# A quantised linear layer on one core: weight tiles transposed by VectorE blocks and DMA instead of TensorE

**Profiler page.** One profiled execution on the slowest core, in us unless ns is written; L12 is line 12 of the kernel. 1 busy time (PEld: TensorE's weight loads), 2 busy tenths in 40 slices (PEclk: granted clock), 3 DMA queues, 4 the chain that ended last, 5 costly groups with the idle time before them and its releaser, 6 DMA issues.

```text
span 240.6 us, 2595 instructions
## 1 busy us (share of the span) xinstructions
PE 205.3 (85%) x896; PEld 165.3 (69%) x896; DVE 151.3 (63%) x255; ACT 95.5 (40%) x104; POOL 66.9 (28%) x41
## 2 busy tenths in 40 slices
PE   0770181986699999999999999999999999999993
PEld 0410160765488888888888888888888888888893
DVE  0988876999917855775577557764866488521110
ACT  3659536885416603650464046405530453000000
POOL 1079969899960004000400040004000300000000
PEclk9999997797979999999999999999999999999999
DMA  5990886999100444523004446320044440000455
GB/s 127 225 201 20 211 211 174 238 228 218 30 3 1 87 87 89 111 65 87 3 0 87 87 90 110 97 55 0 4 87 87 87 90 0 0 0 20 96 119 116
DMA packets 47100, 21.96 MB, mean 91 GB/s; under 512 B 37744, under 2 KB 45936, under 8 KB 47088
## 3 DMA queue, kind: packets, MB, share of 16 engines
q1 hardware_dynamic: 44768, 21.51, 40.0%
q10 hardware_dynamic: 2320, 0.30, 0.8%
HBM read 13.41 MB, written 8.39 MB: 91 GB/s over the span
## 4 chain that ended last, share of the span: by engine, by line
PE 73%; POOL 8%; DVE 8%; issue 4%; DMA 3%; ACT 1%; SPq 1%; DVEq 0%; POOLq 0%
PE acc L268 22%; PE acc L270 21%; PE acc L269 21%; POOL xl L614 6%; DVE v L480 3%; DVE osb L462 3%; PE acc L252 2%; DMA un<-in_L_cond_lora_A_dram 2%; PE acc L231 2%; DMA un<-in_L_cond_weight_dram 1%; POOL at L633 1%; PE acc L241 1%; PE acc L240 1%; ACT xh L318 1%; PE acc L284 1%
## 5 line engine op out<-in xcount | busy, mean ns | idle before, releaser
L268 PE MATMUL acc<-xh,wh 128*128 128x512 f32 x248 | 101.4, 409 | 11.3 <-DVE wl L497 7.0
L269 PE MATMUL acc<-xl,wh 128*128 128x512 f32 x248 | 99.1, 399 | 0.0
L270 PE MATMUL acc<-xh,wl 128*128 128x512 f32 x248 | 98.9, 399 | 0.0
L480 DVE COPY_PREDICATED v<-masks,acc 128x512 f32<-128x512 int32 x112 | 74.2, 722 | 1.8 <-ACT masks L327 1.1
L336 ACT ACTIVATE masks<-un,nthr 128x1024 f32<-128x1024 f32 x49 | 55.8, 1152 | 24.9 <-DVE v L480 23.8
L268 PEld LDWEIGHTS acc<-xh,wh 128*128 128x128 f32 x248 | 48.3, 195 | 22.2 <-issue 8.2
L270 PEld LDWEIGHTS acc<-xh,wl 128*128 128x128 f32 x248 | 48.1, 194 | 10.6
L269 PEld LDWEIGHTS acc<-xl,wh 128*128 128x128 f32 x248 | 48.5, 195 | 9.7
L515 DVE STREAM_TRANSPOSE osb<-acc 128x512 f32<-128x512 f32 x31 | 22.2, 715 | 51.8 <-PE acc L270 51.7
L608 POOL TENSOR_TENSOR un<-un,rscale 128x1024 f32<-128x1024 f32 x7 | 13.3, 1899 | 103.9 <-DVE un L470 103.9
L614 POOL TENSOR_TENSOR xl<-osb,xh 128x1024 fp32r<-128x1024 f32 x16 | 37.9, 2388 | 3.9 <-ACT xh L318 3.6
(11 more groups left out here) (58 smaller groups left out, 75.1 us busy)
## 6 DMA issues: line engine op xcount, KB each, us to landing
out_dram<-osb SPq DMA_DIRECT2D x60, 128.0 KB, 2.5
xraw<-in_x_dram SPq DMA_DIRECT2D x44, 128.0 KB, 3.6
un<-in_L_cond_weight_dram SPq DMA_DIRECT2D x32, 128.0 KB, 3.3
osb<-in_x_dram SPq DMA_DIRECT2D x20, 128.0 KB, 3.5
un<-in_L_cond_lora_A_dram SPq DMA_DIRECT2D x2, 256.0 KB, 4.3
v<-in_L_cond_lora_B_dram SPq DMA_DIRECT2D x4, 64.0 KB, 2.6
out_dram<-osb SPq DMA_DIRECT2D x4, 64.0 KB, 2.0
out_dram<-osb ACTq DMA_DIRECT2D x4, 64.0 KB, 2.2
```

The source lines that it names most:

```text
L268: nc.tensor.matmul(acc[:, n % 2, :], wh[:, j % 2, k, :], xh[:, k, toks], start=k == 0, stop=False)
L269: nc.tensor.matmul(acc[:, n % 2, :], wh[:, j % 2, k, :], xl[:, k, toks], start=False, stop=False)
L270: last = nc.tensor.matmul(acc[:, n % 2, :], wl[:, j % 2, k, :], xh[:, k, toks], start=False, stop=k == KT - 1)
L480: nc.vector.copy_predicated(v_half(j, h), m.bitcast(I32), codes[:, k + 1, j, :, h].unsqueeze(2).unsqueeze(3) .to_broadcast([P, NA, KH, Q]) ...
```

**Old kernel.**

| what | value |
|---|---|
| time, median of three runs | 242.35 us (242.22 to 243.75) |
| the profiled execution: time, span | 242.38 us, 240.6 us |
| TensorE busy 72 to 212 us | all of it, at full granted clock |
| VectorE busy 72 to 95, 95 to 118, 118 to 141 us | 15.46, 15.67, 15.68 us |
| GpSimd busy 95 to 118, 118 to 141 us | 2.25, 2.25 us |
| ScalarE busy 95 to 118, 118 to 141 us | 8.84, 9.04 us |
| evacuation by VectorE (L515), mean | 715 ns |
| low-rank addition by VectorE, half a tile (L470), mean | 664 ns |
| scaling by GpSimd (L608), low part of x by GpSimd (L614), mean | 1899, 2388 ns |
| high part of a whole x block by ScalarE (L318), mean | 1047 ns |
| evacuations of tile 1 start (cells 0 to 3) | 79.38, 85.73, 91.17, 97.58 us |

**Computes.**

```python
def _L0_cond_ref(x, weight, scale_log, codebook, lora_A, lora_B):
    lora_delta = lora_B @ lora_A * (LORA_ALPHA / LORA_RANK)      # 32 / 64
    cb = codebook / jnp.clip(jnp.max(jnp.abs(codebook)), 1e-08)  # 8 codes
    scale = jnp.exp(scale_log)                                   # one per row and group of 128
    wg = (weight + lora_delta).reshape(O, I // GROUP, GROUP)     # 1024 x 1024
    normalized = wg / scale
    thresholds = (cb[:-1] + cb[1:]) * 0.5
    idx = jnp.searchsorted(thresholds, normalized, side='left')
    w = cb[idx]                                                  # its value; the rest serves gradients
    w_eff = (w * scale).reshape(O, I) + lora_delta
    return x @ w_eff.T
x = x + _L0_cond_ref(x, ...)                                     # x: 2048 x 1024, float32
```

**Modification.** Tiles 0 to 2 are turned by TensorE as before. For tiles 3 to 7 VectorE transposes the finished tile in its 32x32 blocks into one half of the buffer `xraw`; 16 DMAs on the queue of SyncE move the blocks to their places in the other half, in pieces of 32 floats; ScalarE copies the high part of the whole tile from there, and GpSimd subtracts it for the low part. VectorE, ScalarE and the loads run two tiles ahead of TensorE instead of one, and the order of their work is changed for it.

```diff
@@ -133,6 +136,10 @@
 
         def low_rank_term(j):
             return acc[:, BANK_D + 2 * (j % 2):BANK_D + 2 * (j % 2) + 2, :].rearrange("p n e -> p (n e)")
+
+
+        blocks = xraw[:, 0, :, :].rearrange("p t i -> p (t i)")
+        moved = xraw[:, 1, :, :].rearrange("p t i -> p (t i)")
 
         def x_slot(n):
 
@@ -183,6 +190,18 @@
                     sp.wait_ge(s_xT, n - XRING + 1)
                 for a in range(NA):
                     sp.dma_start(x_slot(n)[Q * a:Q * (a + 1), :, :], xt[n, a]).then_inc(s_x[n % XRING], 16)
+
+            def move_blocks(j):
+
+                sp.wait_ge(s_vT, j - BY_DMA + 1)
+                if j > BY_DMA:
+
+                    sp.wait_ge(s_wl, 2 * j)
+                for q in range(NA):
+                    src = blocks[Q * q:Q * (q + 1), :].rearrange("p (k a b) -> p a k b", k=KT, a=NA)
+                    for a in range(NA):
+                        to = moved[Q * a:Q * (a + 1), :].rearrange("p (k q b) -> p q k b", k=KT, q=NA)
+                        sp.dma_start(to[:, q, :, :], src[:, a, :, :]).then_inc(s_moved, 16)
 
             def store(j, c):
 
@@ -203,12 +222,20 @@
             load_w(2)
             for n in range(10, NX):
                 load_x(n)
+            load_w(3)
             for j in range(1, NJ):
+                stores = j % PAIR == PAIR - 1
+                if stores:
+                    store(j, 0)
+                if j + 3 < NJ:
+                    load_w(j + 3)
+                if stores:
+                    store(j, 1)
+                    store(j, 2)
                 if j + 2 < NJ:
-                    load_w(j + 2)
-                if j % PAIR == PAIR - 1:
-                    for c in range(NC if j < NJ - 1 else NC - 1):
-                        store(j, c)
+                    move_blocks(j + 2)
+                if stores and j < NJ - 1:
+                    store(j, NC - 1)
             for n in range(2):
                 store_last(sp, n, (0, 1))
             for c in range(NC):
@@ -291,12 +318,12 @@
             turn_weight(0, 0)
             for j in range(NJ):
                 for c in range(NC if j < NJ - 1 else NC - 1):
-                    if c == NC - 1 and j + 1 < NJ:
+                    if c == NC - 1 and j + 1 < BY_DMA:
                         turn_weight(j + 1, 0)
                     cell_half(j, c, 0)
                     if j == 0 and c == 0:
                         turn_weight(0, 1)
-                    if c == NC - 1 and j + 1 < NJ:
+                    if c == NC - 1 and j + 1 < BY_DMA:
                         turn_weight(j + 1, 1)
                     cell_half(j, c, 1)
                     if c == 0 and j + 2 < NJ:
@@ -342,6 +369,11 @@
                     act.wait_ge(s_main, NC * (j - 1))
                 nc.scalar.copy(wh[:, j % 2, KH * h:KH * (h + 1), :],
                                acc[:, BANK_W, :].rearrange("p (k o) -> p k o", k=KH)).then_inc(s_wh, 1)
+
+            def moved_hi(j):
+                act.wait_ge(s_moved, 16 * NA * NA * (j - BY_DMA + 1))
+                act.wait_ge(s_main, NC * (j - 1))
+                nc.scalar.copy(wh[:, j % 2, :, :], moved.rearrange("p (k o) -> p k o", k=KT)).then_inc(s_wh, 2)
 
             act.wait_ge(s_b, 16 * NA)
             nc.scalar.copy(bdup, braw.unsqueeze(2).to_broadcast([P, NJ, 2, R])).then_inc(s_b2, 1)
@@ -379,12 +411,24 @@
                 x_hi(7 + k)
             x_hi(NX - 2)
             x_hi(NX - 1)
-            for j in range(1, NJ):
-                for h in range(2):
-                    w_hi(j, h)
+            for h in range(2):
+                w_hi(1, h)
+            for k in range(TH):
+                mask(2, k)
+            for k in range(TH):
+                mask(3, k)
+                if k in (1, 2):
+                    w_hi(2, k - 1)
+            for j in range(2, NJ):
+
+                if j + 2 < NJ:
+                    mask(j + 2, 0)
+                    mask(j + 2, 1)
                 if j + 1 < NJ:
-                    for k in range(TH):
-                        mask(j + 1, k)
+                    moved_hi(j + 1)
+                if j + 2 < NJ:
+                    for k in range(2, TH):
+                        mask(j + 2, k)
             for n in range(2):
                 store_last(act, n, (2, 3))
 
@@ -490,6 +534,15 @@
                     dve.wait_ge(s_sum, 2 * j + h + 1)
                     d = v[:, j % 2, P * j:P * (j + 1)]
                     nc.vector.tensor_tensor(d, d, ident[:, :], ALU.add).then_inc(s_diag, 1)
+
+            def turn_blocks(j):
+                dve.wait_ge(s_sum, 2 * (j + 1))
+                dve.wait_ge(s_diag, j + 1)
+                if j == BY_DMA:
+                    dve.wait_ge(s_xT, NX)
+                else:
+                    dve.wait_ge(s_moved, 16 * NA * NA * (j - BY_DMA))
+                nc.vector.transpose(blocks, v[:, j % 2, :]).then_inc(s_vT, 1)
 
             def w_lo(j, h):
                 dve.wait_ge(s_wh, 2 * j + h + 1)
@@ -563,29 +616,59 @@
             for h in range(2):
                 finish(1, h)
             evacuate(0, 2)
-            EVAC_AT = {0: 0, 3: 1}
-            for j in range(1, NJ):
-
-                if j + 1 < NJ:
+            for h in range(2):
+                add_low_rank(2, h)
+            for h in range(2):
+                w_lo(1, h)
+            evacuate(0, NC - 1)
+            for k in range(TH):
+                for h in range(2):
+                    pick(2, k, h)
+                if k == 3:
+                    evacuate(1, 0)
+            for h in range(2):
+                finish(2, h)
+            evacuate(1, 1)
+            for h in range(2):
+                add_low_rank(3, h)
+            evacuate(1, 2)
+            for k in range(TH):
+                for h in range(2):
+                    pick(3, k, h)
+                if k in (1, 2):
+                    w_lo(2, k - 1)
+                if k == 4:
+                    evacuate(1, 3)
+            for h in range(2):
+                finish(3, h)
+            turn_blocks(3)
+            for j in range(2, NJ - 1):
+
+                evacuate(j, 0)
+                more = j + 2 < NJ
+                if more:
                     for h in range(2):
-                        add_low_rank(j + 1, h)
-                for h in range(2):
-                    w_lo(j, h)
-                evacuate(j - 1, NC - 1)
-                if j + 1 < NJ:
-                    for k in range(TH):
+                        add_low_rank(j + 2, h)
+                    for k in range(2):
                         for h in range(2):
-                            pick(j + 1, k, h)
-                        if k in (2, 5):
-                            evacuate(j, 0 if k == 2 else 1)
+                            pick(j + 2, k, h)
+                evacuate(j, 1)
+                if more:
+                    for k in range(2, TH - 1):
+                        for h in range(2):
+                            pick(j + 2, k, h)
+                evacuate(j, 2)
+                if more:
                     for h in range(2):
-                        finish(j + 1, h)
-                    evacuate(j, 2)
-                else:
-                    for c in range(NC - 1):
-                        evacuate(j, c)
-                    for part in range(2):
-                        evacuate_last(part)
+                        pick(j + 2, TH - 1, h)
+                    for h in range(2):
+                        finish(j + 2, h)
+                    turn_blocks(j + 2)
+                evacuate(j, 3)
+            for c in range(NC - 1):
+                evacuate(NJ - 1, c)
+            for part in range(2):
+                evacuate_last(part)
 
         @block.gpsimd
         def _(pool):
@@ -595,9 +678,11 @@
                                     base=0, pattern=[[-1, P]], channel_multiplier=1).then_inc(s_const, 1)
 
             def begin(j):
-                if j >= 2:
-
+
+                if BY_DMA + 2 > j >= 2:
                     pool.wait_ge(s_wT, 2 * (j - 1))
+                if j >= BY_DMA + 2:
+                    pool.wait_ge(s_vT, j - 1 - BY_DMA)
                 nc.gpsimd.tensor_copy(v[:, j % 2, :].rearrange("p (k a d) -> p k a d", k=KT, a=NA),
                                       scaled0[:, j, :, :].unsqueeze(3).to_broadcast([P, KT, NA, Q])
                                       ).then_inc(s_init, 1)
@@ -607,6 +692,11 @@
                 u = un[:, j % 2, :].rearrange("p (g d) -> p g d", g=G)
                 nc.gpsimd.tensor_tensor(u, u, rscale[:, j, :].unsqueeze(2).to_broadcast([P, G, P]), ALU.mult
                                         ).then_inc(s_n, 1)
+
+            def moved_lo(j):
+                pool.wait_ge(s_wh, 2 * (j + 1))
+                nc.gpsimd.tensor_tensor(wl[:, j % 2, :, :], moved.rearrange("p (k o) -> p k o", k=KT),
+                                        wh[:, j % 2, :, :].bitcast(F32), ALU.subtract).then_inc(s_wl, 2)
 
             def x_lo(n):
                 pool.wait_ge(s_xh, n + 1)
@@ -648,6 +738,9 @@
```

(5 more changed lines are left out.)

**Outcome.** New time over old: 1.0247, so slower.

| | before | after |
|---|---|---|
| time, median | 243.05 us (242.22 to 244.04, 4 runs) | 249.12 us (247.42 to 250.72, 4 runs) |
| the profiled execution: time, span | 242.38 us, 240.6 us | 249.56 us, 247.5 us |
| ratio after to before | | 1.0247, 95% interval 1.0162 to 1.0332 |

A forecast was written before the change was run, and what follows sets the result against it. TensorE, always busy from the second tile on, was taken as the bound. The sum was 242.35 - 4.5 + 1.0 + 0.4, with 0.4 for waits not seen: 239.65 us, range 237.0 to 245.5 us.

The forecast's parts named there:

- the size of the move: Tile 3's move through DMA: 4,096 pieces take 5 us, with issue and landing 6 to 9, 7.5 in the sum.
- VectorE's round fits in the 22 us of a tile: After tile 3's delay, VectorE's work for each tile fits in the 22 us of a tile.
- The transposes: TensorE, tiles 3 to 7: ten groups of four transposes removed, about 0.45 us each, save 4.5 us on the path.
- The single wait: TensorE's second group at tile 2 waits about 1.0 us, once, for the low part behind two rounds of picks.
- The small delay at the end of tile 2: Evacuation (2,2) comes near 121.7 us against about 121.3 wanted, behind tile 3's high part: 0.4 us more.
- The other side: Move landing after 12 us: TensorE waits 5 us at tile 3, 3 in three later tiles; near 251 us.

**Why the prediction was wrong.**

**The main cause.** The kernel lost about 6 us (249.12 against 243.05 us, ratio 1.0247) because the move between the two halves of the buffer is 16 DMAs on one queue, and each issue holds that queue about 0.61 us, nearly the same for 32 KB (611 ns) as for 16 KB (601 ns). In the first tile moved the last of them is out after 10.5 us, and the high part of the weight tile can start only 1.4 us later; behind it on ScalarE stand the masks of the tile after, behind these VectorE's picks, behind the picks the evacuation that frees TensorE's bank. Four runs settle it. With the move left out the kernel took 239.08 us; with 16 DMAs of half the size 247.59; with 8 DMAs of full size, hence the same bytes as those 16 of half size, 239.10; with all 16, half of them issued from ScalarE's queue, 239.69. The kernel before, beside these four, took 242.24. The number of issues on one queue decides, the pieces do not. Why an issue of this copy takes 0.61 us is not shown.

**The step that failed** was the size of the move. It was priced by its pieces: four stores, 2,048 pieces, were taken to land in about 2.5 us, so 4,096 pieces would take 5, and with issue and landing 6 to 9 us, 7.5 in the sum. From the end of tile 3's block transpose (106.99 us) to its high part (118.91 us) it took 11.9. Two things were wrong in it. The 2.5 us are the median of one store of 128 KB, 512 pieces, from its own issue to its landing, and not of four; a figure of that kind (1.9 us for a DMA of the move) hides the queue ahead of the DMA. And pieces are not what is paid for: halving them changed an issue only from 611 to 601 ns. The trace of the kernel before already had the times for which DMA instructions hold SyncE's queue (shortest, median and longest ns):

```profile
L191 SPq DMA_DIRECT2D out_dram<-osb x60: 315/509/1014, 80.1 to 233.3; - x60
L185 SPq DMA_DIRECT2D xraw<-in_x_dram x44: 312/432/637, 5.9 to 56.6; - x44
```

At the stores' 0.51 us, sixteen in a row with the last one's landing of 2.5 us come to an estimated 15 x 0.509 + 2.5 = 10.1 us, more than the 6 to 9 that were allowed for. With it fell the step that VectorE's round fits in the 22 us of a tile: with this move it took 23.8 to 24.6 us.

The Trainium skill says in "DMA: Bandwidth & Descriptors", section "Issuing engines are not separate DMA queues", that issuing from several engines at once saves only the sequencer's time to initiate, which is usually small beside the transfer. The first half agrees with the run on two queues, where an issue was no shorter (618 and 638 ns) and only their sum on one queue fell, from 10.5 to about 5.5 us. As to the second half, one issue of the move (0.61 us) is a third of the 1.9 us that one DMA takes to landing, but sixteen on one queue are 10.5 us, which is not small; here the measurement decides.

**What was right.** The transposes were put at 4.5 us for five tiles; a tile's step fell from 23.63 to 22.66 us, 0.97 each or 4.85. The single wait where the first low part of tile 2 stands behind picks of tile 3 was put at 1.0 us and cost 0.91. The small delay at the end of tile 2 was put at 0.4 us with the high part 7.5 us after the block transpose. In the kernel with two queues the high part came 7.6 us after it, and the third evacuation of tile 2 delayed TensorE by 0.24 us; 0.39 us more came from the second one, whose masks there waited behind ScalarE's own issues. With 8 DMAs, where it came 6.7 us after, there was no delay. So with a move of the assumed length the sum comes close: the kernel with two queues gained 2.55 us (239.69 against 242.24), where 2.70 had been forecast. That 239.69 is within 0.1 us of the forecast 239.65 is luck: its executions lay between 238.98 and 240.94 us, and terms that were off by 0.1 to 0.4 us partly made up for each other.

**The other side, as it had been described.** A move of 12 us was named as the way to about 251 us: 5 us of waiting at tile 3 and 3 us in each of three later tiles. The mechanism came true: masks, picks and the evacuation did stand behind the high part. The sizes did not. Its terms add up to 252.85 us (242.35 - 4.5 + 1.0 + 5 + 9), not 251. That the measured 249.12 came near 251 is luck: fewer and shorter waits were partly made up by a clock that nobody had priced. At tile 3 the gap was 4.76 us. Later tiles waited only once, 1.63 us ahead of tile 6: VectorE's round with the slow move took 23.8 to 24.6 us (from one block transpose to the next, 105.74, 129.57, 153.40, 177.87, 202.46 us), and TensorE's step 22.7, so the round falls behind by 1 to 2 us a tile, and the delay at tile 3, which held TensorE (a step of 30.42 us) far longer than VectorE (a round of 23.83), had first given it a lead. Not forecast was the clock: after the wait of 4.6 us TensorE was granted 0.50 (1.2 GHz) for about 6 us, which cost 2.98 us more. The price is not fixed: with 16 DMAs of half the size a wait of 4.4 us at the same place was followed by a cell of 7.15 us, 1.70 us more than the 5.45 at full clock. After the wait of 1.63 us the granted clock was 1.00 (197.5 to 203 us). With the move on two queues there was no long wait, and the clock stayed at 1.00 from 118 to 141 us.

Of the difference between the two profiled executions, 1.10 us had arisen before the first step that the change reorders. The four experimental kernels, which have the same code there as the changed one, lay between 0.35 us less and 1.78 us more than before at the same place. This is taken as variation between executions; its cause stays open.

**What to carry to other kernels.**

When work moves from an engine to DMA, count the issues on the queue that must make them, before the bytes: 16 issues took 10.5 us here, and half as many (with half of the tile left unmoved), or two queues, turned a loss of 6 us into a gain of 3.1 or 2.6. Then look at what stands behind the wait for the transfer in each engine's own order: the high part could start some 6.7 us after the block transpose without cost, because work stood ahead of it, and at 11.9 us everything queued behind it was late. A wait of TensorE after which its clock is low is paid twice (here 4.76 us and 2.98), so price it from a trace that has one.

**What was not expected of the hardware.**

Issuing a DMA within SBUF of 32 KB in 256 pieces held SyncE's queue 611 ns (median of 80), one of 16 KB in 128 pieces 601 ns, a load of 128 KB from HBM 432 ns and a store of 128 KB to it 509 ns (in the kernel before): halving what an issue carries saved 10 ns, and load and store, with four times the bytes, held the queue for less time. What sets the cost of an issue stays open; it did not follow the bytes. ScalarE's queue took 638 ns for the same DMA, at the same time as SyncE's. After 4.6 us without work TensorE ran at 0.50 for some 6 us, and the cell that began there took 8.43 instead of 5.45 us.
